# A hybrid state-space and mixture-of-experts layer on one core: the upward feed-forward products slip from batch to batch, and the last batch's squares run on ScalarE

**Trace summary.** How to read it: one execution, slowest core, us unless ns; L and a number is a source line. 1 busy time by engine, 2 the same in 40 slices (tenths; PEclk the granted TensorE clock), 3 DMA queues, 4 the chain that set the end, 5 groups by cost and what they waited for, 6 DMA issues and landing times.

```text
span 329.5 us, 5043 instructions
## 1 busy us (share of the span) xinstructions
PE 281.9 (86%) x1758; PEld 247.0 (75%) x1758; DVE 246.1 (75%) x603; ACT 149.9 (45%) x283; POOL 153.4 (47%) x181
## 2 busy tenths in 40 slices
PE   0998889997999989992796629699999999999990
PEld 1887668785788768881474419599999999999990
DVE  3268963969668795759877939989897887979730
ACT  1663346245275444483016413366465655656400
POOL 5444260241564227367104382429882745645271
PEclk9999999999999999998778567999999999999997
DMA  7959603000050001400000020446574767653042
GB/s 234 365 176 380 256 1 130 1 0 0 0 193 0 0 0 45 147 32 33 2 0 32 0 72 3 162 162 159 170 195 138 196 194 223 188 179 38 0 53 23
DMA packets 14038, 34.45 MB, mean 105 GB/s; under 512 B 1664, under 2 KB 9664, under 8 KB 11968
## 3 DMA queue, kind: packets, MB, share of 16 engines
q1 hardware_dynamic: 10176, 29.41, 25.1%
q0 software_dynamic: 3712, 4.72, 9.1%
q10 hardware_dynamic: 128, 0.03, 0.1%
HBM read 28.89 MB, written 5.28 MB: 104 GB/s over the span
## 4 chain that ended last, share of the span: by engine, by line
PE 52%; DVE 27%; DMA 5%; issue 4%; ACT 4%; POOL 3%; SPq 3%; ACTq 1%; POOLq 0%; DVEq 0%
PE bank L825 23%; PE bank L1108 13%; DVE dense L1385 5%; PE bank L927 5%; DVE dense L1252 3%; DVE dense L1386 3%; DMA x<-in_x 3%; DVE dense L1392 3%; PE bank L990 2%; PE bank L1085 2%; POOL out L554 2%; PE bank L943 2%; DVE dense L1372 1%; PE bank L1138 1%; SPq L324 1%
## 5 line engine op out<-in xcount | busy, mean ns | idle before, releaser
L554 POOL DMA_INDIRECT out<-eo,slot x24 | 36.6, 1527 | 41.0 <-DVE eo L1540 33.9
L779 ACT ACTIVATE hs_all<-bank 128x288 f32<-128x288 f32 x64 | 26.3, 411 | 33.0 <-PE bank L825 33.0
L825 PE MATMUL bank<-xT_hi,w_hi 128*128 128x288 f32 x128 | 39.7, 310 | 1.0 <-DVE xT_lo L1528 1.0
L825 PE MATMUL bank<-xT_hi,w_lo 128*128 128x288 f32 x128 | 38.9, 304 | 0.0
L825 PE MATMUL bank<-xT_lo,w_hi 128*128 128x288 f32 x128 | 38.6, 302 | 0.0
L927 PE MATMUL bank<-keep 128*128 128x256 f32 x128 | 36.5, 424 | 0.0
L544 POOL DMA_INDIRECT xg<-xf_s,slot x24 | 28.8, 1201 | 16.3 <-issue 6.6
L1108 PE MATMUL bank<-hs_hi_all,w_hi 128*128 128x288 f32 x112 | 34.6, 309 | 0.0
L825 PE MATMUL bank<-xhT,dense 128*128 128x256 f32 x144 | 33.8, 394 | 0.0
L1108 PE MATMUL bank<-hs_hi_all,w_lo 128*128 128x288 f32 x112 | 33.1, 295 | 0.0
L1108 PE MATMUL bank<-hs_lo_all,w_hi 128*128 128x288 f32 x112 | 33.0, 295 | 0.0
(11 more groups left out here) (224 smaller groups left out, 649.9 us busy)
## 6 DMA issues: line engine op xcount, KB each, us to landing
wraw<-in_w SPq DMA_DIRECT2D x16, 1024.0 KB, 5.5
dense<-da_s SPq DMA_DIRECT2D x8, 512.0 KB, 4.6
dense<-in_in_projT SPq DMA_DIRECT2D x1, 1160.0 KB, 7.2
keep<-in_up SPq DMA_DIRECT2D x1, 1024.0 KB, 9.4
keep<-in_down SPq DMA_DIRECT2D x1, 1024.0 KB, 11.9
xf_s<-xf SPq DMA_DIRECT2D x4, 256.0 KB, 2.1
out<-shn SPq DMA_DIRECT2D x4, 256.0 KB, 2.2
x<-in_x SPq DMA_DIRECT2D x2, 256.0 KB, 6.2
```

The costliest lines, as they stand in the source:

```text
L554: gp.indirect_dma_start(out, bass.IndirectOffsetOnAxis(ap=rows_of(t, c), axis=0), eo[0:SUBS[c], t % 2, c, :], None, compute_op=ALU.add)\
L779: act.activation(hs[:, f, 0:n], pH[f % 3][:, 0:n], ACT.Silu).then_inc(s["hs_ready"], 1)
L825: ins = pe.matmul(out_, l, r, start=(n == 0), stop=(n == len(pairs) - 1))
```

**Old kernel.**

| what | before |
| --- | --- |
| time, median of 3 | 331.07 us |
| profiled execution: time, span | 331.31 us, 329.5 us |
| TensorE busy | 281.9 us (86%) |
| VectorE busy | 246.1 us (75%) |
| ScalarE busy | 149.9 us (45%) |
| GpSimd busy | 153.4 us (47%) |
| chain that ended last | TensorE 52%, VectorE 27%, DMA 5%, issue 4%, ScalarE 4%, GpSimd 3% |
| TensorE busy, tenths, 40 slices | 0998889997999989992796629699999999999990 |
| granted clock, tenths, 40 slices | 9999999999999999998778567999999999999997 |

**Reference program.**

```python
# x: (4, 256, 256); D_INNER = 512, 8 heads of 64, state 64, conv 4, 8 experts, 2 of them per token
xn = layernorm(x)
x = x + attn(xn) + ffn(xn)

def attn(x):                                   # a Mamba2 block, then routed experts
    h = mamba2(rmsnorm(x)) + x                 # in-projection, causal conv, silu, scan, gate, out-projection
    return h + moe(rmsnorm(h))                 # each token goes to 2 of 8 experts (256 -> 1024 -> 256)

def ffn(x):
    rw, _ = top_k(x @ gate_w, 2)
    shared = square(relu(x @ up_w)) @ down_w   # 256 -> 1024 -> 256
    y = shared + (x @ expert_weight) * rw.sum(-1, keepdims=True)
    return layernorm(y) * gamma + beta
```

**Patch.**

`AHEAD` tells how many of the four upward pairs of each batch run in the pass before it: 4, 3, 2 and 0. The others run at the start of the batch's own pass; in the last pass two run there and two between the heads. The expert product moves behind the transposes of the next batch, and in the last pass behind the third pair of heads. The downward products are dealt out anew (`BETWEEN` by batch and pair of heads, `MEANWHILE` for the rest of the last batch), and wait for their own square instead of for all. In the last pass ScalarE squares; the copies and sums of the last downward products all come after the routing. The hardware loop becomes straight code, since the passes differ.

```diff
--- before.py
+++ after.py
@@ -261,7 +261,7 @@
             gsq_ready gsum_ready h1_ready h1T_ps h1T_ready h_ready hit_ready hT_ps
             hT_ready inv_ready lanes_ready nl_early nl_last carried_ready excl_ready ohs_ready orank_ps totals_ps tiles_ready
             hit_o_ready otab_ready otab_ps oslot_ready L_ready ld_down ld_rows ld_small ld_up ld_win ld_wo
-            ld_x0 ld_x1 ld_x2 lg_ps lg_ready ln_ready M_ready o_ps parts_ready oh_early_ready pool pw_ready rank_ps relu_ready
+            ld_x0 ld_x1 ld_x2 lg_ps lg_ready ln_ready M_ready o_ps parts_ready oh_early_ready pool pw_ready sq_last rank_ps relu_ready
             rmoe_ready rr_ready rssm_ready sh_ready slot_ready sq_ready ssq2_ready ssq_ps scaled_ready
             ssq_ready tab_ps tile_ready u_ready up_ps vtab_ready wexp_ps wo_ready wslot_ready
             wtab_ps wtab_ready xbc_ps xdt_ready xf_ready xf_stored xn_ready xnT_ps xnT_ready xres_ready xs_ready
@@ -282,12 +282,12 @@
 
         gathered = [s["gathered0"], s["gathered1"]]
         LASTB = BATCH - 1
+        AHEAD = (PAIRS, 3, 2, 0)
 
         def batches(eng, body):
 
-            with eng.Fori(0, LASTB) as b:
-                body(b, False)
-            body(LASTB, True)
+            for b in range(BATCH):
+                body(b, b == LASTB)
 
         def x_tile(b, half):
             return x[:, bass.ds(b * HALF + half, 1), :].rearrange("p a d -> p (a d)")
@@ -499,6 +499,8 @@
             for b in range(BATCH):
                 i, last = b + 1, b == LASTB
                 if not last:
+                    for q in range(AHEAD[b], PAIRS):
+                        square(b, q)
                     dt_mid(chain, i)
                     dt_out(chain, i)
                 for n in range(1 if last else 2):
@@ -513,7 +515,7 @@
                     scaled_ffn(chain, b - 1)
                     base(chain, b - 1)
                 norm_pow(b + 1, rssm[:], ssq[:], s["ssq_ready"], s["rssm_ready"])
-                if not last:
+                if not last and AHEAD[i]:
                     square(i, 0)
 
                 wait_alone(gp, s["ssq2_ready"], HALF * (b + 1))
@@ -524,7 +526,7 @@
                     residuals(chain, b)
                     base(chain, b)
                 if not last:
-                    for q in range(1, PAIRS):
+                    for q in range(1, AHEAD[i]):
                         square(i, q)
 
             residuals(chain, LASTB)
@@ -673,6 +675,12 @@
                 act.activation(u[:, 2 * q:2 * q + 2, :].rearrange("p a t -> p (a t)"), pW[q % 2][:, :], ACT.Relu)\
                     .then_inc(s["relu_ready"], 1)
 
+            def square_last(q):
+
+                act.wait_ge(s["relu_ready"], PAIRS * LASTB + q + 1)
+                uq = u[:, 2 * q:2 * q + 2, :].rearrange("p a t -> p (a t)")
+                act.activation(uq, uq, ACT.Square).then_inc(s["sq_last"], 1)
+
             def copy_down(b, half):
                 act.wait_ge(s["dn_ps"], HALF * b + half + 1)
                 act.copy(sh[:, half, :], pW[half][:, 0:D]).then_inc(s["sh_ready"], 1)
@@ -717,16 +725,24 @@
             def body(b, last):
                 i = b + 1
                 if not last:
+                    for q in range(AHEAD[b], PAIRS):
+                        relu(b, q)
                     copy_T(i, False)
                     decays(i)
                 else:
                     for c in range(2):
                         w1_round(0, c)
+                    for q in range(2):
+                        relu(b, q)
+                        square_last(q)
                     for c in range(2):
                         w2_round(0, c)
+                    for q in range(2, PAIRS):
+                        relu(b, q)
+                        square_last(q)
                 act.wait_ge(s["fn_ready"], HALF * b)
-                copy_down(b, 0)
                 if not last:
+                    copy_down(b, 0)
                     decays_out(i)
                     copy_down(b, 1)
                     decay_row(i, False)
@@ -738,8 +754,8 @@
                     silu_z(i, 0)
                     scale_conv(i)
                     silu_z(i, 1)
-                    relu(i, 0)
-                    relu(i, 1)
+                    for q in range(min(2, AHEAD[i])):
+                        relu(i, q)
                 for half in range(HALF):
                     act.wait_ge(s["h1_ready"], HALF * b + half + 1)
                     act.activation(h[:, half, :], h1[:, half, :], ACT.Square, accum_out=ssq2[:, half:half + 1])\
@@ -750,8 +766,8 @@
                 if not last:
                     act.wait_ge(s["h1T_ps"], b + 1)
                     act.copy(h1T.rearrange("p k t -> p (k t)"), tB[:, :]).then_inc(s["h1T_ready"], 1)
-                    relu(i, 2)
-                    relu(i, 3)
+                    for q in range(2, AHEAD[i]):
+                        relu(i, q)
             batches(act, body)
 
 
@@ -783,7 +799,8 @@
                 act.wait_ge(s["eoT_ps"], KD * nth + k + 1)
                 act.copy(eoT[:, k, 0:n], pD[k][:, 0:n]).then_inc(s["eoT_ready"], 1)
 
-            copy_down(LASTB, 1)
+            for half in range(HALF):
+                copy_down(LASTB, half)
             for k in range(KD):
                 xT_round(0, 0, k, NTOK)
             for t in range(NE):
@@ -920,10 +937,15 @@
             pe.wait_ge(s["wo_ready"], 1)
             pe.wait_ge(s["gate_ready"], 1)
 
-            BETWEEN = (1, 1, 2, 2, 2, 2, 2, 1)
-            MEANWHILE = (2, 1, 0, 5)
-
-            def ffn_down(half, f):
+            BETWEEN = ((2, 4, 4, 3), (3, 4, 5, 4), (3, 4, 5, 4), (0, 0, 2, 1))
+            MEANWHILE = (3, 5, 1, 1, 0, 3)
+
+            def ffn_down(b, half, f):
+                if half == 0:
+                    if b == LASTB:
+                        pe.wait_ge(s["sq_last"], f // 2 + 1)
+                    else:
+                        pe.wait_ge(s["sq_ready"], PAIRS * b + f // 2 + 1)
                 ins = pe.matmul(pW[half][:, 0:D], tok(u, f, half), wdn[:, f, :], start=(f == 0), stop=(f == KU - 1))
                 if f == KU - 1:
                     ins.then_inc(s["dn_ps"], 1)
@@ -932,9 +954,17 @@
 
             def meanwhile(j):
 
-                at = KU + sum(MEANWHILE[:j])
+                at = sum(BETWEEN[LASTB]) + sum(MEANWHILE[:j])
                 for half, f in downs[at:at + MEANWHILE[j]]:
-                    ffn_down(half, f)
+                    ffn_down(LASTB, half, f)
+            assert sum(BETWEEN[LASTB]) + sum(MEANWHILE) == len(downs)
+
+            def ffn_expert(b):
+
+                pe.wait_ge(s["relu_ready"], PAIRS * (b + 1))
+                for half in range(HALF):
+                    ins = product(pW[half][:, D:2 * D], [(tok(xnT, k, half), wexp[:, k, :]) for k in range(KD)])
+                ins.then_inc(s["wexp_ps"], 1)
 
             def out_product(places, ks):
 
@@ -964,20 +994,16 @@
             def body(b, last):
                 i = b + 1
 
-                pe.wait_ge(s["relu_ready"], PAIRS * (b + 1))
-                for half in range(HALF):
-                    ins = product(pW[half][:, D:2 * D], [(tok(xnT, k, half), wexp[:, k, :]) for k in range(KD)])
-                ins.then_inc(s["wexp_ps"], 1)
-
-
+                for q in range(2) if last else range(AHEAD[b], PAIRS):
+                    ffn_up(b, q)
                 pe.wait_ge(s["xdt_ready"], HALF * (b + 1))
-                pe.wait_ge(s["sq_ready"], PAIRS * (b + 1))
                 n = 0
                 if not last:
-                    n = KU * HALF - sum(BETWEEN)
+                    enter(i)
+                    ffn_expert(b)
+                    n = KU * HALF - sum(BETWEEN[b])
                     for half, f in downs[:n]:
-                        ffn_down(half, f)
-                    enter(i)
+                        ffn_down(b, half, f)
 
                 for hd in range(0, NH, 2):
                     pe.wait_ge(s["M_ready"], NH * b + hd + 2)
@@ -991,9 +1017,13 @@
                     for yb, m, cols in heads:
                         pe.matmul(yb[:, P:], xdt[:, 1, cols], m[:, SEQ:SB], start=False, stop=True)\
                             .then_inc(s["y_ps"], 1)
-                    more = 2 if last else BETWEEN[hd] + BETWEEN[hd + 1]
+                    if last and hd < 4:
+                        ffn_up(b, 2 + hd // 2)
+                    if last and hd == 4:
+                        ffn_expert(b)
+                    more = BETWEEN[b][hd // 2]
                     for half, f in downs[n:n + more]:
-                        ffn_down(half, f)
+                        ffn_down(b, half, f)
                     n += more
                     if hd == 0 and not last:
                         project_dt(i)
@@ -1001,11 +1031,13 @@
                 if last:
                     pe.wait_ge(s["g_ready"], 2 * b + 1)
                     out_product(pO_last, range(KI // 2))
+                    meanwhile(0)
                     pe.wait_ge(s["g_ready"], 2 * (b + 1))
```

(21 more changed lines are left out.)

**Forecast.** TensorE was taken to bound closely until the last batch, then the decay scans. Terms: 4 - 2 - 1 = +1 us at full clock, 4 + 1 - 1 = +4 at low, about +2 between: 332.8 us, range 328.5 to 336.0.

**Outcome.** The edit cost 3.2% of the run time.

The changed kernel takes 344.46 us in the median of four runs (339.72 to 347.55), the kernel before 330.99 us in the median of four (330.89 to 331.51). The ratio is 1.032, with a 95% interval of 1.022 to 1.043: slower. The ratio rests on the two faster runs, 343.85 and 339.72 us, and the profiled execution is the one of 345.07 us.

The account below looks back on a forecast made before the run.

Parts of the forecast that it names:

- Little of the four pairs' 7 us comes back: Earlier batches: four upward pairs, 7 us, leave them, but the product then waits for the unmoved residual sum; little returns.
- The half sum waits for the eighth downward product: Batches 1 and 2: the eighth product runs behind the third pair of heads, delaying the half sum; 2 and 2.5 us.
- leftover squares: Squares still beside the scans, counted with the half-sum waits of batches 1 and 2 in one term of +4 us.
- the sum for the batches: Batches 1 and 2: half-sum waits of 2 and 2.5 us, with squares left beside the scans, put at +4 us.
- a chance of +1 us in the last batch: Last batch: a new idle stretch before it, 4 us or more, may lower the clock early; +1 instead of -2 us.
- The last batch, -2 us at full clock and +1 at low: Last batch: squares gone and heads sooner, against eight downward products; net -2 us at full clock, +1 at low.
- The heads kept up: Last batch: its late heads would keep up at full clock, 5 us sooner.
- The low clock: Last batch: idle before it, 4 us or more, may lower the clock early; upward pairs then take 3.5 us each.
- The 2 us for the squares: Last batch: GpSimd's three squares, 3.65 us, leave the place beside the scans, worth 2 us.
- The tail at full clock, -1 us: Tail products: running at full clock, they return 1 us.
- The strongest way to faster: Other slack hides the half-sum wait and the clock holds through the last batch: about 327.5 us; faster had chance 0.34.

**Why the prediction failed in size.**

The prediction was slower, 332.8 us, between 328.5 and 336.0. The kernel was slower, and took 344.46 us, outside the range. The main cause of the measured outcome: the upward products that left the ends of the first three batches had kept TensorE at work there, and the downward products were dealt out anew with them. Without the fill TensorE's clock fell from 2.4 to 1.2 GHz for a part of the starts of batches 1 and 2 (granted clock 0.69 and 0.74 in the profiled run; batches are counted from 0), which cost about 4.5 us; the new dealing made VectorE wait 2.05 us in each of these batches for the half sum, its addition of the first half of the downward products, which lengthened each by 1.75 us; and in the last batch eight downward products ahead of the gated sum, the sum of squares that the norm of the state-space output needs, took back what the squares on ScalarE gave. With unread products in the empty places, the product that closes the half sum back ahead of the third pair of heads, and the eight products moved behind the gated sum, the changed kernel took 1.002 of the kernel before, against 1.032.

Point by point:

- Little of the four pairs' 7 us comes back, since the residual sum does not move. Right, and too mild: nothing came back. TensorE idled 4.51 us behind the output product of the batch before the last, and batch 1, with a pair less in it, took 38.65 us even with the clock held and no half-sum wait, against 38.92 us before.
- The half sum waits for the eighth downward product in batches 1 and 2, 2 and 2.5 us, with leftover squares 4 us in all. (The two alone are 4.5; the sum went on with 4.) The mechanism was right, and the cost is 1.75 us a batch, 3.5 in all: third to fourth pair of heads went from 2.73 to 4.47 us, and back to 2.73 us with the products dealt 4, 4, 4, 4. The leftover squares stretched one scan of batch 1 and two of batch 2 to 1.2 us, but in that trace TensorE reached the first heads later than VectorE, so they cost nothing there.
- The failed step: the sum for the batches held only the wait, and the clock came in only as a chance of +1 us in the last batch. It belonged in batches 1 and 2, behind the holes that the moved pairs leave, and there it was put at nothing. In the profiled runs batches 1 and 2 together grew by 9.2 us, not 4: 3.5 for the half sum, about 4.5 for the clock (2.27 us in batch 1, from two runs that differ in the clock there; 2.2 us in batch 2, with unread products in the empty places), and 1.4 us for two pairs ahead of the heads of batch 2. Already one pair less was enough in the profiled run: eight instructions of an upward pair took 3.62 us at the start of batch 1, against 1.89 us. It did not happen in every run: one list up to there gave 0.69 in one execution and 1.00 in another.
- The last batch, -2 us at full clock and +1 at low: it came out at +0.14 us against the first trace of the kernel before, and at about +2 us against a second one, whose last pass took 31.06 us. The heads kept up at a clock of 1.00, and the scans that had run beside GpSimd's squares fell to their usual length. The eight products cost 2.7 us (the pass took 30.88 us with them moved behind, 33.54 us with them). The low clock came where it was expected, at the start (0.63 from 154 to 165 us), but did not cost the 3 us between -2 and +1: with unread products ahead and 1.00 at the start, the first heads came only 0.84 us sooner, waiting for VectorE, and the pass took 34.16 us. The 2 us for the squares are near what they give alone: the scans beside them had been 1.9 us longer, and with all upward products in their old places the last pass took 30.40 and 29.10 us in two variants, against 31.06 to 33.40 us.
- The tail at full clock, -1 us: no. From the last residual to the first gathered rows it is 0.23 us less, and the clock from 189 to 204 us was 0.51 (before, from 185 to 200 us, 0.61).
- The experts were left out of the sum, and took 3.57 us more in the profiled run. The kernel before, run once more, took 139.1 us there too, where its first trace has 136.07: scatter between runs, at a clock of 0.68 or 1.00 from 210 to 220 us. Not shown is whether the changed kernel falls there more often: its own trace and those of six variants of it all have 138.5 to 140.0 us, while of three traces with the old order and GpSimd's squares two have 136 us and one 139. Its four runs spread over 7.8 us, those of the kernel before over 0.6 us beside them and over 4.3 us beside the experiments.
- The strongest way to faster, 327.5 us by slack that hides the wait and a clock that holds: neither happened. The part of it that exists is the squares alone: with all upward products in their old places they give 0.996 of the kernel before (0.993 to 0.9995), and with the last sums early again 0.995 (0.992 to 0.998).

The Trainium skill, in "TensorE: Matmul & The Clock Gate", section "Why this matters for your kernels", warns of idle gaps of TensorE between bursts of matmuls, which bring it back to the lower clock. This trace agrees at the 4.51 us gap: the transposes behind it took 1.12 us, at full clock 0.60 to 0.66 us. In batch 1 the clock fell behind shorter waits, which the last part tells.

**What to carry to other kernels.**

Work that fills a wait may be free even where the wait ends the stretch: before it is moved away, ask what clock TensorE has behind the hole. Where one product among many closes a sum that another engine reads in order, deal the products out by that last one, not by their number; and ahead of a signal that the last chain waits for put nothing that could stand behind it. Moved work needs a look at three places: the hole it leaves, the signal it now delays, and the clock between the two.

**What the runs showed that I had not expected.**

- The clock fell without a long gap. In the changed kernel's batch 1 the longest waits ahead of the drop, near 70 us, were 0.79 and 0.67 us, and the clock from 68 to 79 us was 0.69. With the same TensorE list up to there, the run with the eight products moved behind had 1.00 from 65 to 75 us. One list gives either level. The changed kernel's four executions are ordered by their mean clock: 339.72 us at 0.932, 343.85 at 0.915, 345.07 at 0.910 and 347.55 at 0.905.
- Unread work shortened two batches: with seven unread upward pairs more in all, about 12.4 us of TensorE at full clock (an estimate), batches 1 and 2 took 41.10 and 41.89 us instead of 42.67 and 44.06.
- A scan of 128 columns on VectorE took 1.42 or 1.43 us beside a GpSimd sum or product, and 0.39 to 0.40 us without one; both read two inputs from on-chip memory. The Trainium skill, in "SBUF — State Buffer", section "SBUF: two separate sides", states for such a pair an exclusive lock on shared ports, held for a whole instruction. These traces agree: the long scan ended 0.28 us after the GpSimd instruction beside it (151.32 us after 151.04 in the kernel before, 171.82 us after 171.54 in the changed kernel, 159.98 us after 159.70 with the squares alone on ScalarE).
